# Causal attention with its value product in three short passes, groups written out, a new order of units and a reordered start

**Profiler page.** One profiled execution on the slowest core, in us unless ns is written; L12 is line 12 of the kernel. 1 busy time (PEld: TensorE's weight loads), 2 busy tenths in 40 slices (PEclk: granted clock), 3 DMA queues, 4 the chain that ended last, 5 costly groups with the idle time before them and its releaser, 6 DMA issues.

```text
span 4797.6 us, 77269 instructions
## 1 busy us (share of the span) xinstructions
PE 4389.7 (91%) x21728; PEld 3094.7 (65%) x21728; DVE 2602.8 (54%) x6435; ACT 2343.2 (49%) x4021; POOL 1608.8 (34%) x1735
## 2 busy tenths in 40 slices
PE   5898999899989999999979899998999899989899
PEld 3887666566646566666659776665666566666665
DVE  3655677376655353636246557764775563636362
ACT  1665778478722323223236657774777222323232
POOL 1432888388800000000013328883887000000000
PEclk7999999999999999999989999999999999999999
DMA  5331000000043232323242400000000532322322
GB/s 184 73 81 24 24 17 10 17 17 19 7 119 96 60 82 55 82 54 85 78 130 60 95 16 17 19 7 18 18 17 14 137 82 54 85 62 71 73 60 79
DMA packets 174282, 275.79 MB, mean 57 GB/s; under 512 B 21124, under 2 KB 148066, under 8 KB 168490
## 3 DMA queue, kind: packets, MB, share of 16 engines
q1 hardware_dynamic: 171538, 266.29, 21.7%
q10 hardware_dynamic: 2352, 4.72, 0.3%
HBM read 87.91 MB, written 37.66 MB: 26 GB/s over the span
## 4 chain that ended last, share of the span: by engine, by line
PE 76%; issue 7%; DVE 6%; ACT 5%; POOL 3%; DMA 2%; SPq 1%; DVEq 0%; POOLq 0%; ACTq 0%
PE SC L839 39%; PE TP L839 18%; PE OV L839 14%; PE TP L942 3%; POOL QS L1751 2%; DVE cmax L1551 2%; ACT Pb L1295 2%; ACT PHI L1300 2%; DVE cmax L1596 1%; DMA KB<-tvx_d 1%; DVE un L1540 1%; PE TP L1145 1%; DMA res_d<-XN 1%; PE TP L1074 0%; PE SC L1074 0%
## 5 line engine op out<-in xcount | busy, mean ns | idle before, releaser
L1751 POOL TENSOR_TENSOR QS<-Pb,PHI 128x384 fp32r<-128x384 f32 x1344 | 1318.2, 1010 | 446.2 <-ACT PHI L1300 446.0
L1295 ACT ACTIVATE Pb<-SC 128x768 f32<-128x768 f32 x864 | 701.7, 812 | 328.0 <-PE SC L839 314.5
L1326 ACT ACTIVATE Pb<-SC 128x768 f32<-128x768 f32 (+1 forms) x528 | 412.2, 782 | 821.2 <-PE SC L839 819.8
L1699 POOL TENSOR_SCALAR Wg<-Wg 128x512 f32<-128x512 f32 x16 | 23.9, 1492 | 2008.8 <-DVEq L460 1753.8
L839 PE MATMUL SC<-XN,Wg 128*128 128x384 f32 x1536 | 520.5, 502 | 60.2 <-issue 39.5
L1300 ACT ACTIVATE PHI<-SC 128x768 fp32r<-128x768 f32 (+1 forms) x864 | 573.7, 664 | 0.0
L1551 DVE TENSOR_REDUCE cmax<-SC 128x1 f32<-128x512 f32 x732 | 459.4, 628 | 119.7 <-PE SC L839 119.5
L1551 DVE TENSOR_REDUCE cmax<-TP 128x1 f32<-128x512 f32 x708 | 449.5, 635 | 114.0 <-PE TP L839 113.4
L839 PE MATMUL SC<-QS,KST 128*128 128x384 f32 x1728 | 507.0, 375 | 1.8 <-DVE QS L1533 1.8
L839 PEld LDWEIGHTS SC<-XN,Wg 128*128 128x128 f32 x1536 | 301.0, 197 | 272.0 <-issue 81.5
L839 PE MATMUL SC<-KST,QS 96*128 96x512 f32 (+3 forms) x1020 | 435.4, 431 | 42.4 <-DVE cmax L1551 24.3
(11 more groups left out here) (157 smaller groups left out, 7454.6 us busy)
## 6 DMA issues: line engine op xcount, KB each, us to landing
QM<-QHc SPq DMA_DIRECT2D x96, 288.0 KB, 3.3
QB<-QLc SPq DMA_DIRECT2D x96, 288.0 KB, 3.6
res<-res_d SPq DMA_DIRECT2D x96, 192.0 KB, 2.4
KB<-KA SPq DMA_DIRECT2D x96, 192.0 KB, 3.6
QA<-QHc SPq DMA_DIRECT2D x192, 96.0 KB, 3.3
KST<-KH SPq DMA_DIRECT2D x48, 288.0 KB, 4.3
QB<-anx_d SPq DMA_DIRECT2D x96, 144.0 KB, 6.0
Wg<-in_wgrp SPq DMA_DIRECT2D x17, 768.0 KB, 5.2
```

Source lines behind the costliest of these rows:

```text
L1295: nc.scalar.activation(dst.rearrange("p (k n) -> p k n", k=2), ST[:, n % 2, :, 0:CH], ACT.Exp).then_inc(f_ex, 1)
L1326: nc.scalar.activation(Pb[:, o:o + w * CH].rearrange("p (k n) -> p k n", k=w), ST[:, n % 2, 0:w, 0:CH], ACT.Exp).then_inc(c_ex, 1)
L1699: nc.gpsimd.tensor_scalar(q, q, scale, None, ALU.mult).then_inc(s_ws, 1)
L1751: nc.gpsimd.tensor_tensor(PLO[:, n % 3, k * CH:(k + 1) * CH], Pb[:, o:o + CH], PHI[:, n % 3, k * CH:(k + 1) * CH].bitcast(F32), ALU.subtract)\
```

**Timings so far.**

| what | value |
|---|---|
| median of three runs | 4800.31 us (4800.29 to 4803.26) |
| the profiled execution | 4799.42 us, span 4797.6 us |
| TensorE products, busy | 4389.7 us, 91% of the span |
| TensorE weight loads, busy | 3094.7 us, 65% |
| VectorE, busy | 2602.8 us, 54% |
| ScalarE, busy | 2343.2 us, 49% |
| GpSimd, busy | 1608.8 us, 34% |
| granted TensorE clock, mean | 0.967 of full speed |

**Task.**

```python
    def _L1_conv_ref(x, Wq, Wk, Wv, Wo, rel_pos_bias, particle_rel_pos_bias):
        H = 8
        B, N, T, C = x.shape
        hd = C // H
        L = N * T
        xf = x.reshape(B, L, C)
        q = (xf @ Wq).reshape(B, L, H, hd).transpose(0, 2, 1, 3)
        k = (xf @ Wk).reshape(B, L, H, hd).transpose(0, 2, 1, 3)
        v = (xf @ Wv).reshape(B, L, H, hd).transpose(0, 2, 1, 3)
        att = jnp.einsum('bhqd,bhkd->bhqk', q, k) * (1.0 / math.sqrt(hd))
...
        att = att + bias_t + bias_p
        causal = jnp.tril(jnp.ones((T, T), dtype=bool))
        att = jnp.where(causal[None, None, None, :, None, :], att, -jnp.inf)
        att = jax.nn.softmax(att.reshape(B, H, L, L), axis=-1)
        y = att @ v
        y = y.transpose(0, 2, 1, 3).reshape(B, L, C) @ Wo
        return y.reshape(B, N, T, C)
...
    x = x + _L0_conv_ref(_gn(x), L0_conv_W_qkv, L0_conv_b_qkv, L0_conv_rpb, L0_conv_W_proj, L0_conv_b_proj)
    x = x + _L1_conv_ref(_gn(x), L1_conv_Wq, L1_conv_Wk, L1_conv_Wv, L1_conv_Wo, L1_conv_rel_pos_bias, L1_conv_particle_rel_pos_bias)
```

**Modification.** In causal attention the values are split into a high part and a low part, side by side in `V1`, and ScalarE evaluates the exponential twice, once into `Pb` and once rounded into `PHI1`. GpSimd subtracts the two into `PLO1`, and the product with the values becomes three float32r products in place of one float32 product. `PHI1` and `PLO1` lie over the queries, which go to DRAM first and are fetched from there. The units run in another order. The groups and the loop in `na` are written out in Python; the barrier between a projection and its group goes, and TensorE does not wait at most barriers between groups. In `load` ScalarE copies all tiles, and VectorE only takes statistics. The table fetches follow the first stores, and the table products move from `norm` into the first projection.

```diff
@@ -143,7 +143,7 @@
 MAX_ROW = D1 + 2 * 16
 
 
-CAUSAL_UNITS = list(zip([0, 1] * TG, [0, 0, 1, 1, 2, 2, 3, 3, 4, 4, 5, 5]))
+CAUSAL_UNITS = list(zip([0, 1] * TG, [2, 3, 4, 5, 5, 4, 3, 2, 1, 1, 0, 0]))
 UNITS1 = len(CAUSAL_UNITS)
 
...
@@ -159,6 +159,10 @@
     STEP_AT[_s] = len(STEP_AT)
 NSTEP = len(STEPS1)
 LAST1 = [STEP_AT[u, len(causal_pairs(u)) - 1] for u in range(UNITS1)]
+TILE_AT = [0]
+for _u, _p in STEPS1:
+    TILE_AT.append(TILE_AT[-1] + len(causal_pairs(_u)[_p]))
+TILES1 = TILE_AT[-1]
 
 
...
                     [("QHc", [P, T], F32R), ("QLc", [P, T], F32R), ("KA", [P, H1, T], F32R),
                      ("KB", [P, H1, 2, T], F32R), ("QA", [P, QSLOTS, CH], F32R),
                      ("QB", [P, QSLOTS, NG1, CH], F32R),
-                     ("QM", [P, 2, NG1, CH], F32R), ("VF", [P, NT, H1, V1W], F32)],
+                     ("QM", [P, 2, NG1, CH], F32R), ("V1", [P, NT, H1, 2 * V1W], F32R)],
                     [("yT", [P, 2, KC, CH], F32), ("res", [P, 2, CH], F32), ("xs", [P, NT, C], F32),
                      ("sk", [P, 4, T], F32R), ("gt", [P, 8, RUNP], F32)])
...
+        QA, QB, QM, V1 = o["QA"], o["QB"], o["QM"], o["V1"]
+
+        PHI1, PLO1 = (x[:, :].rearrange("p (s n) -> p s n", s=3) for x in (QHc, QLc))
         yT, res, xs, sk, gt = o["yT"], o["res"], o["xs"], o["sk"], o["gt"]
 
...
@@ -455,43 +465,41 @@
             eng.wait_ge(semaphore, value)
             eng.sem_inc(s_held, 1)
 
-        def phase_end(eng, n):
+        def phase_end(eng, n, go_on=False):
 
             eng.drain().then_inc(s_bar, 1)
-            hold(eng, s_bar, ENGINES * n)
-
-        def run_phases(eng, setup, load, norm, proj, na, selfa, causal, outp, final):
-
+            if not go_on:
+                hold(eng, s_bar, ENGINES * n)
+
+        def run_phases(eng, setup, load, norm, proj, na, selfa, causal, outp, final, go_on=False):
+
+            ends = iter(range(1, 100))
             setup()
             for b in range(B):
-                ph = b * PH
                 load(b)
-                phase_end(eng, ph + 1)
+                phase_end(eng, next(ends))
                 norm(b, 0)
-                phase_end(eng, ph + 2)
-                with eng.Fori(0, G0) as g:
+                phase_end(eng, next(ends))
+                for g in range(G0):
                     proj("na", b, g)
-                    phase_end(eng, ph + g * 2 + 3)
                     na(b, g)
-                    phase_end(eng, ph + g * 2 + 4)
-                with eng.Fori(0, G0) as g:
+                    phase_end(eng, next(ends), go_on)
+                for g in range(G0):
                     proj("self", b, g)
-                    phase_end(eng, ph + g * 2 + (3 + 2 * G0))
                     selfa(b, g)
-                    phase_end(eng, ph + g * 2 + (4 + 2 * G0))
+                    phase_end(eng, next(ends), go_on and g + 1 < G0)
                 outp(b, 0)
-                phase_end(eng, ph + (3 + 4 * G0))
+                phase_end(eng, next(ends))
                 norm(b, 1)
-                phase_end(eng, ph + (4 + 4 * G0))
-                with eng.Fori(0, G1) as g:
+                phase_end(eng, next(ends))
+                for g in range(G1):
                     proj("causal", b, g)
-                    phase_end(eng, ph + g * 2 + (5 + 4 * G0))
                     causal(b, g)
-                    phase_end(eng, ph + g * 2 + (6 + 4 * G0))
+                    phase_end(eng, next(ends), go_on and g + 1 < G1)
                 outp(b, 1)
-                phase_end(eng, ph + (5 + 4 * G0 + 2 * G1))
+                phase_end(eng, next(ends))
                 final(b)
-                phase_end(eng, ph + (6 + 4 * G0 + 2 * G1))
+                phase_end(eng, next(ends))
 
...
                     sp.dma_start(anx_d[row:row + 16].rearrange("r h n -> (r h) n"), src.bitcast(F32))\
                         .then_inc(s_tab, 16)
-                sp.wait_ge(s_tt, 2)
-                for h in range(8):
-                    sp.dma_start(tt_d[h], tbl[:, h, :]).then_inc(s_tts, 16)
                 hold(sp, s_tab, 5 * 16)
 
             def weights(n):
@@ -614,15 +619,15 @@
                     hold(sp, s_xe, b * NT + (CREDIT + (part + 1) * w))
                     sp.dma_start(res_d[:, :, part * w * P:(part + 1) * w * P],
                                  XN[:, :, part * w * P:(part + 1) * w * P]).then_inc(s_save, 16)
-                    if b == 0 and part == 0:
+                    if b == 0 and part == 1:
                         gather_part()
-                    if b == 0 and part == 1:
-                        gather_tables()
+                if b == 0:
+                    gather_tables()
 
             def norm(b, layer):
-                sp.dma_start(Wo.ap(), a["wo"][layer]).then_inc(s_wo, 16)
                 if b == 0 and layer == 0:
                     store_tables()
+                sp.dma_start(Wo.ap(), a["wo"][layer]).then_inc(s_wo, 16)
...
-                                hold(sp, s_lo, gi * (2 * NCH) + 2 * (c + 1))
+                            if CAUSAL_UNITS[u][1] == c - 1:
                                 if u < 2:
                                     max_queries(u)
                                 score_queries(u)
+                        hold(sp, s_lo, gi * (2 * NCH) + 2 * (c + 1))
+                        for i, q in enumerate((QHc, QLc)):
+                            sp.dma_start(q_d[i, :, cols], q[:, cols].bitcast(F32)).then_inc(c_qd, 16)
                 if kind == "causal":
                     hold(sp, c_cst, b * 96 + 96)
...
-                    hold(sp, s_tts, 8 * 16)
-                    table(g * H0)
+                    if b == 0 and g == 0:
+                        sp.wait_ge(s_tt, 2)
+                        for h in range(8):
+                            sp.dma_start(tt_d[h], tbl[:, h, :]).then_inc(s_tts, 16)
                     hold(sp, s_pe, (gi + 1) * NV)
                     sp.dma_start(v_d.rearrange("(t p) n -> p t n", p=P),
...
             def max_queries(u):
 
                 (j, c), slot = CAUSAL_UNITS[u], u % 2
-                src = QHc[D1 * j:D1 * j + D1, c * CH:(c + 1) * CH].bitcast(F32)
-                src = src.rearrange("p (o n) -> p o n", o=1).to_broadcast([D1, NG1, CH])
+                src = bass.AP(q_d.tensor, D1 * j * T + c * CH, [[T, D1], [0, NG1], [1, CH]])
                 sp.dma_start(QM[0:D1, slot].bitcast(F32), src).then_inc(c_qm[slot], 16)
...
 
-            def tables():
-                pe.wait_ge(s_const, 16 * 17)
-                pe.wait_ge(s_gt, 16 * 8)
-                for n in range(2):
-                    for i in range(4):
-
-                        table = gt[:, 4 * n + i, :].rearrange("p (r c) -> p r c", c=PADC)[:, :, 0:28]
-                        mm(TB[i][:, 0:TTW], rev, table, start=True, stop=True).then_inc(s_setp, 1)
-                    if n == 0:
-                        pe.wait_ge(s_tt, 1)
+            def tables(n):
+                if n == 0:
+                    pe.wait_ge(s_const, 16 * 17)
+                    pe.wait_ge(s_gt, 16 * 8)
+                else:
+                    pe.wait_ge(s_tt, 1)
+                for i in range(4):
+
+                    table = gt[:, 4 * n + i, :].rearrange("p (r c) -> p r c", c=PADC)[:, :, 0:28]
+                    mm(TB[i][:, 0:TTW], rev, table, start=True, stop=True).then_inc(s_setp, 1)
 
             def load(b):
...
                 mm(SC[:, 512:512 + KC], avg[:, :], dv[:, :], start=True, stop=True).then_inc(s_gp, 1)
-                if b == 0 and layer == 0:
-                    tables()
 
...
                 gi = group_index(kind, b, g)
                 pe.wait_ge(s_w, gi * 16 + 16)
+                first = kind == "na" and b == 0 and g == 0
                 for n in range(NV if kind == "na" else 0):
+                    if first and n in (0, 2):
+                        tables(n // 2)
                     values(gi, n)
+                if first:
+                    pe.wait_ge(s_tt, 2)
                 for c in range(NCH):
                     for m in (1, 0):
...
                 last.then_inc(s_pv, 1)
 
             def na(b, g):
+
+                pe.wait_ge(s_lo, (group_index("na", b, g) + 1) * (2 * NCH))
+                pe.wait_ge(s_qc, (b * G0 + g + 1) * (2 * NCH))
+                pe.wait_ge(s_pe, (group_index("na", b, g) + 1) * NV)
                 n0 = b * (G0 * H0 * NT) + g * (H0 * NT)
-                with pe.Fori(0, H0 // 2) as hp:
+                for hp in range(H0 // 2):
                     m0 = n0 + hp * (2 * NT)
                     total = 2 * NT
...
-                    pe.wait_ge(c_ex, n0 + (CREDIT + n - 1))
+                    pe.wait_ge(c_eh, n0 + (CREDIT + n - 1))
                     for k, t in enumerate(causal_pairs(u)[p]):
                         cols = slice(t * P, (t + 1) * P)
                         mm(ST[:, n % 2, k, 0:CH], KA[:, j, cols], QA[:, slot, :], start=True, stop=False)
@@ -1106,9 +1130,11 @@
                     t, j = tiles[k], CAUSAL_UNITS[u][0]
```

(148 more changed lines are left out.)

4 lines of the change are left out of this document (1 added, 3 removed).

**Outcome.** Change in run time: -2.5%.

The changed kernel takes 4680.09 us (median of four runs, 4679.0 to 4682.36). The ratio to the kernel before is 0.9747, with a 95% interval of 0.973 to 0.9764: a gain of 121.7 us (4801.78 - 4680.09, the kernel before run beside it) where about 240 us had been forecast, and 20 us above the upper end of the range.

The account below looks back on a forecast made before the run. TensorE was taken to bound the causal part; gains of 120 to 160, 30 to 60, 50 to 80 and perhaps 10 us, less 30 us for waits, made some 240 us: 4560 us, 4470 to 4660 us at 8 in 10.

Parts of the forecast that it names:

- TensorE bounds the loop of a causal group: Causal attention: TensorE busy over nine tenths of a 229 us group; its loop estimated at about 145 us, 166 us before.
- the new order brings 30 to 60 us: Causal units: row maxima spread over almost all steps, hiding the nearly 7 us wait for distance rows; 30 to 60 us.
- the start: Load and first stores: perhaps 10 us gained.
- the 30 us taken off for waits: Causal loop: GpSimd's 127 us a group fits only narrowly beside TensorE's about 145 us, so 30 us come off the gain.
- The short passes: Causal value product: three passes at 0.48 to 0.53 us a tile against 0.645 us; 120 to 160 us over 1008 tiles.
- Loops and barriers: Loops written out remove stops at some ten back edges, and one barrier per group goes; 50 to 80 us.
- GpSimd's pace: Causal loop: subtraction at 1.4 us, not 1.01 us, makes it 176 us, kernel near 4,850 us; slower given 0.05.

**Why the prediction was only half right.**

**The outcome.** The kernel became 121.7 us faster, not 240 us, for two causes that pull apart. The main gain is the value product in three short passes: with one full product put back, and the second exponential and GpSimd's subtraction left out with it, the kernel takes 104.5 us more, 4784.6 us. Loops written out give, by difference, some 67 us in layer 0, and start and load about 21 us. Against that, the new order of units sends 459 KB of distance rows, instead of 153 KB, ahead of the query stores and key copies of each causal group; with 280 KB of them fetched later and nothing else changed, the kernel takes 4597.1 us, about 80 us less. 104.5 + 67 + 21 - 80 = 112.5 us, which comes within 10 us of the measured gain. It is a tally and no proof: each term was taken away from the changed kernel alone, and two changes in layer 1 are left out of it that seem to offset each other, the queries' way through DRAM (no run took it away) and the barriers that went (88 us there).

**What was right.** TensorE bounds the loop of a causal group, and that loop, from its first step to the next projection, was estimated at about 145 us: the second group's measured 143.6 us, 171.0 us before. Over eight groups the loops gained some 207 us. The openings, from a group's projection to its first step, took back 182 us of it.

**The step that failed: the new order brings 30 to 60 us.** The prediction saw that the maxima would spread over the steps and that a wait of nearly 7 us for distance rows would go. Both came true: with the old order put back, a group's loop takes 152.2 us instead of 143.6 us, and the 7 us piece, in the chain of waits in seven of eight groups before, is in none with the new order and in three with the old one. But the same order makes the first units large, and the opening of a group was never summed. It grew from 58.4 to 78.8 us, with a stop of 10.3 us in which TensorE waits for the key copies, and the granted clock there fell from 0.96 to 0.88. With the old order put back the opening is 59.0 us and the whole kernel takes 4591.1 us: the order costs 89 us where 30 to 60 us were credited. That difference of 119 to 149 us is as large as the whole miss of 118 us. Smaller errors the other way, in the start and in the 30 us taken off for waits, roughly make up for the short passes.

**Why the stop is there.** Three things meet. The distance rows, in copies of 17 rows, trickle in at some 26 GB/s. The query stores, new in this change, are issued behind them, and the first is seen to land 18.8 us after issue. And the key copies of later chunks stand in program order behind the wait for that landing. With the copies freed of that wait the kernel takes 4626.2 us; with the larger rows moved away, 4597.1 us, and the store is seen to land after 9.0 us. The Trainium skill, "DMA: Bandwidth & Descriptors", section "Why a DMA increments its semaphore by 16 and not by 1", says that a copy runs on the largest number of engines up to 16 that divides the size of the slowest dimension on both of its sides; for 17 rows that would be one engine. The trace agrees: while these rows move, the mean busy share of the 16 engines is 0.07, and one of 16 would be 0.06. No run changed the number of rows, so that 17 rows are the reason for the slow rate is argued and not shown; that the rows ahead of the store set its landing is shown.

**The short passes, forecast at 120 to 160 us: right in kind, too large.** A tile's three passes take 0.52 us against 0.645 us, 0.12 us less, the low end of the forecast. In the kernel 104.5 us of it arrive, 0.104 us for each of 1008 tiles. Part of the rest lies in the clock: behind the stop the loop's first 4.4 us ran at 0.50 of full speed in the changed kernel, and at 1.00 with the full product. The remainder was not separated.

**Loops and barriers, forecast at 50 to 80 us: right in size for layer 0 alone (73.3 us), and put down partly to the wrong thing there.** With every barrier back layer 0 loses only 6.5 us; the back edges were the price. In layer 1 the same barriers cost 88 us, since they lay the stores and copies bare: TensorE then waits 16.2 us for SyncE after the projection.

**GpSimd's pace, the strongest rival, forecast to cost 30 us: right that it would not win, and even that was too much.** Its subtraction takes 1.016 us beside VectorE's maxima, not 1.4 us, and TensorE's products wait for it 0.7 us in a group and 5.9 us in the whole kernel. It is not far off: with the old order put back, where the last steps have no maxima beside them, the subtraction makes up 8.3% of the chain of work through a group's loop, against 1.4% in the changed kernel.

**What to carry to other kernels.**

When an order of work is changed, sum the opening as well as the steady loop: what is fetched, stored and reduced ahead of the first step changes with it. The copies of 17 rows crawled here, and a store behind them whose landing was waited for inherited their time; such rows are better sent after what the engines need first, which was worth some 80 us. Keep copies that an engine waits for out from behind waits for other transfers' landings, which was worth 54 us.

**What the runs showed of the hardware.**

Copies of 17 rows moved at some 18 to 33 GB/s while the queues otherwise reached over 200 GB/s, and an unrelated store issued behind 459 KB of them took 18.8 us to be seen as landed, 9.0 us behind 178.5 KB and 8.4 us behind 153 KB, instead of the 3.4 to 3.5 us that are the medians of these stores in the changed kernel. A hardware loop's back edge, with the barrier beside it, cost TensorE 4.7 to 5.3 us with nothing to wait for (0.9 us at such a place with the loop written out and the barrier kept), and 6.9 us where a pipeline had to fill again (1.1 us with the loop written out). Behind a stop of 10.3 us the granted clock of the rest of the opening was 0.78 of full speed, which means that part of it ran at the lower of the two levels, 1.2 GHz, and a bank of values took 5.23 us instead of 3.57 us. Little of that shows in the time: with the larger rows moved away the stop was gone, and a group became 11.6 us shorter (222.4 to 210.8 us).
